# LIF steps of a spiking attention block on VectorE, done in two column halves where little else is due

## The chip, the cores and the metric

One Trainium2 chip, one of its cores. The metric is the device time of one launch in microseconds (us), the median of several runs. The kernel before takes 480.38 us (three runs: 480.36, 480.38 and 481.53). VectorE is DVE in the profile, TensorE is PE (its weight loads PEld), ScalarE is ACT, GpSimd is POOL, SyncE is SP.

## The reference

x has shape (T, B, N, C) = (4, 32, 49, 128) in float32. The block is a spiking attention with a residual, and then a mixture of experts (8 experts, 2 for each token, hidden size 512) with a residual. What the change touches is the LIF neuron of the attention, which runs over the leading axis of 128 images as a recurrence:

```
def step(v, x):
    h = v + (x - v) * sg
    s = atan_spike(h - V_TH)          # 1.0 where h >= 1
    v_new = h * (1.0 - s)
    return (v_new, s)
q = qkv(Wq, wq); k = qkv(Wk, wk); v = qkv(Wv, wv)      # each is lif(xf @ W.T)
y = lif(attention(q, k, v), wa)
out = lif(y @ Wp.T + bp, wp)
```

Here `lif` for q, k, v and for the output scans an axis of T*B = 128 steps of N*C = 49 x 128 values; the scan for y has 4 steps. The output LIF depends on y, y depends on q, k and v of the same image, and each LIF state depends on the image before.

## The kernel before

The channel lies on the 128 partitions. The 128 images are done in 16 blocks of 8 (`SB`), one block in a **slot**. Slot s does q, k and v of block s, and, from slot 3 (`LAG`) on, the output LIF of block s - 3 in the same instructions: the tile `H_all` (three buffers, `h` of a slot) has four groups of 49 columns for each image, for q, k, v and output. A step of the recurrence is three VectorE instructions over all groups at once, each of which needs the one before:

- L1267: `h = U + h`, where ScalarE has put sg * x (L660 for q, k, v; L657 for the output) into `h` beforehand;
- L1277: `VV = (h < 1) * h`;
- L1285: `U = VV * OM`, with `OM` = 1 - sg, the decayed state for the next image.

A step is 196 columns wide from slot 3 on (four groups), 147 in slots 0 to 2 (three), and 49 in slots 16 to 18, where only the output is left (L1269 in place of L1267, no L1285). Each of the three instructions waits on a semaphore for the end of the one before (`steps.wait(m)`), since the next instruction reads what this one writes. At the end of a slot L1295 turns the block's `h` into spikes (and L1300 the output's).

**What else VectorE does in the steps.** A slot has 24 points, three for each step, one behind each of the three instructions. At each point `norm_stage` and `gate_stage` issue what is due there: statistics and scale of a layer norm (L811 to L890, L831 for the row statistics), the residual (L897), the choice and the ranks of experts (L924 to L998), at point 10 in certain slots `first_share` (L911, which waits for PE's products at L1459), and at points 12 to 14 the LIF of y (`spike_y`, L856 to L870), which waits for a DMA that brings y back transposed. The slots that have norms, choices or ranks are set by the tables `norm1_slot`, `norm2_slot` and `share1_slot`: the norms stand in slots 0, 2, 4, 7, 9, 11 (first) and 6, 8, 11, 13, 15, 17, 19 (second), `first_share` in slots 0, 1, 3, 5, 9, 10, 12.

**What waits for VectorE and what it waits for.** The spikes of slot s (L1295) let PE turn k and v (L1405) in slot s + 1; ScalarE copies them (L666), PE forms k times v (L1415), then, in a slot with `first_share`, the logits (L1459), on which VectorE waits at point 10 of that slot. PE takes its work in a written order, so in slots behind one with a first norm the turning of the normalised tokens (L1374, which needs ScalarE's L637) stands ahead of L1405. The output's spikes (L1300) let PE turn them (L1437) for the residual L897. From slot 16 on the first pieces of the expert phase are done between the steps, and behind slot 20 VectorE, ScalarE and PE do the 56 pieces of 256 rows (L1513 to L1529 on PE, L1086 to L1115 on VectorE).

The slots as the profile has them (from the first L1267 of each): slot 1 starts at 27.3 us, 2 at 37.9, 3 at 49.4, 4 at 63.1, 5 at 75.3, 6 at 86.5, 7 at 101.0, 8 at 114.0, 9 at 129.0, 10 at 145.6, 12 at 177.0, 14 at 206.7, and the last steps with q, k and v end at 231.1.

Of the kernel before, what the change touches and what calls it, by code (L numbers as in the profile page):

```python
# [5 lines left out]
ALU = mybir.AluOpType  # L6
# [25 lines left out]
def metaformer_block(nc, x, Wq, Wk, Wv, Wp, bp, lif_w, Wg, W1, b1, W2, b2, out):  # L32
    T, B, N, C = x.shape
    TB = T * B
    E, _, HID = W1.shape
    HB = HID // 128
    HEADS = 8
# [8 lines left out]
    SB = 8  # L46
    BLOCKS = TB // SB
    BC = SB * N
    LAG = 3
    Y_BEHIND = 2  # L50
# [6 lines left out]
    CHOOSE_FROM = 11  # L57
    SHARE1_AT = 10
    YROWS = BC + -BC % 16
    Y_AT = 4  # L60
    RESIDUAL_AT, STATS_AT, NORM_AT, SPREAD_AT = 1, 2, 6, 13
# [21 lines left out]
    B1_SLOT = 4  # L83
# [20 lines left out]
    STEP_AT = {(16, 20): 0, (17, 9): 1, (17, 15): 2, (17, 21): 3, (18, 9): 4, (18, 15): 5, (18, 21): 6,  # L104
               (19, 9): 7, (19, 15): 8, (19, 21): 9}
# [46 lines left out]
    share1_slot = {}  # L152
# [7 lines left out]
    def gate_group(slot, behind):  # L160

        return [g for g in range(GATES) if norm2_slot[g] + behind == slot]

    def norms(slot):

        return ([(0, g) for g in range(G) if norm1_slot[g] == slot]
                + [(1, g) for g in range(GATES) if norm2_slot[g] == slot])
# [37 lines left out]
    with ctx:  # L205
        def sb(name, shape, dt=F32):
            return ctx.enter_context(nc.sbuf_tensor(name, shape, dt))
# [13 lines left out]
        U = sb("U", [128, 4, N])  # L221
        VV = sb("VV", [128, 4, N])
        OM = sb("OM", [128, 4, N])
# [21 lines left out]
        osg = sb("osg", [128, 5])  # L245
# [547 lines left out]
        def _(v):  # L793
            steps = Steps(v, dve)
            do = steps.mark
# [3 lines left out]
            def chain(ins):  # L799
                steps.wait(do(ins))  # L800
# [28 lines left out]
            def row_stats(rows):  # L829
                for k in rows:  # L830
                    row_stats_step[0] = do(v.bn_stats(stats[:, k, :], X[:, k, :]))  # L831
# [179 lines left out]
            def gate_stage(slot, point):  # L1011
# [10 lines left out]
                if slot == B1_SLOT and point == SHARE1_AT:  # L1022
                    v.wait_ge(b1_turned, 1)
                    v.tensor_copy(b1c[:], PS[:, GATE_BANK, 0:E * HB]).then_inc(b1_copied, 1)

            def first_norm():

                v.wait_ge(x_in[0], 16)
                row_stats(range(R))
                for stage in range(6):  # L1030
                    norm_stats(0, 0, stage)
                v.wait_ge(lw_exp, 1)
                chain(v.tensor_scalar(osg[:], sg[:], 1.0, None, ALU.add))
                do(v.tensor_copy(y_fires[:], osg[:, 3:4]))
                chain(v.reciprocal(sg[:], osg[:]))
                chain(v.tensor_scalar(osg[:], sg[:], -1.0, 1.0, ALU.mult, ALU.add))
                v.wait_ge(w_in, 16 * 7)
                v.tensor_tensor(bsg[:], bp_c[:], sg[:, 4:5], ALU.mult).then_inc(sg_ready, 1)
                norm_spread(0, 0, 0)
                norm_spread(0, 0, 1)  # L1040
                for k in range(R):
                    m = v.tensor_scalar(XN[:, k, :], X[:, k, :], ln[:, 0, 0, k:k + 1], ln[:, 0, 5, k:k + 1],
                                        ALU.subtract, ALU.mult)
                    if k < R - 1:
                        do(m)
                m.then_inc(xn_ready, 1)
# [209 lines left out]
            for slot in range(END):  # L1256
                if slot == BLOCKS:
                    early_pieces()
                if slot < SLOTS:
                    lo = 0 if slot < BLOCKS else 3  # L1260
                    hi = 4 if slot >= LAG else 3
                    h, cur = H[slot % 3], slice(lo, hi)
                    last = ("qkv", 3, slot - LAG, 0) if slot >= LAG else ("qkv", 2, slot, 0)
                    v.wait_ge(ring_copied, item_rank[last] + 1)
                    for st in range(SB):
                        if slot < BLOCKS:
                            m = do(v.tensor_tensor(h[:, cur, st, :], U[:, cur, :], h[:, cur, st, :], ALU.add))  # L1267
                        else:
                            m = do(v.scalar_tensor_tensor(h[:, 3, st, :], VV[:, 3, :], osg[:, 4:5], h[:, 3, st, :],  # L1269
                                                          ALU.mult, ALU.add))  # L1270
                        y_turn = st == Y_AT and 0 <= slot - Y_BEHIND < BLOCKS
                        norm_stage(slot, 3 * st)
                        gate_stage(slot, 3 * st)
                        if y_turn:
                            spike_y(slot - Y_BEHIND, 0)
                        steps.wait(m)
                        m = do(v.scalar_tensor_tensor(VV[:, cur, :], h[:, cur, st, :], 1.0,  # L1277
                                                      h[:, cur, st, :], ALU.is_lt, ALU.mult))
                        norm_stage(slot, 3 * st + 1)
                        gate_stage(slot, 3 * st + 1)  # L1280
                        if y_turn:
                            spike_y(slot - Y_BEHIND, 1)
                        steps.wait(m)
                        if slot < BLOCKS:
                            m = do(v.tensor_tensor(U[:, cur, :], VV[:, cur, :], OM[:, cur, :], ALU.mult))  # L1285
                        norm_stage(slot, 3 * st + 2)
                        gate_stage(slot, 3 * st + 2)
                        if y_turn:
                            spike_y(slot - Y_BEHIND, 2)
                        steps.wait(m)  # L1290
                    if slot < BLOCKS:
                        if slot >= 2:
                            v.wait_ge(y_done, slot - 1)
                        out_s = spikes[slot % 2][:, :, :, 0:N]
                        m = v.tensor_scalar(out_s, h[:, 0:3, :, :], 1.0, None,  # L1295
                                            ALU.is_ge)
                        m.then_inc(block_done, 1)
                    if slot >= LAG:
                        ob = slot - LAG
                        m = v.tensor_scalar(osp[:, BC * ob:BC * ob + BC],  # L1300
                                            h[:, 3].rearrange("p s n -> p (s n)"), 1.0, None, ALU.is_ge)
                        m.then_inc(osp_ready, 1)
                        if slot >= BLOCKS:
                            v.wait_ge(osp_ready, ob + 1)
                            v.sem_inc(block_done, 1)
                else:
                    for point in range(3 * SB):
                        norm_stage(slot, point)
                        gate_stage(slot, point)
                if slot == 0:  # L1310
                    split_wp()
# [304 lines left out]
```

## Time and profile before

| | |
|---|---|
| median of 3 runs | 480.38 us |
| span of the profiled execution | 478.7 us |
| time outside the span, median less span | 1.7 us |
| instructions | 9842, of them 1299 on VectorE |
| VectorE busy | 366.6 us, 77% of the span |
| PE busy, PE weight loads busy | 341.7 us, 285.6 us |
| stretch of slots 0 to 15 | 17.2 to 231.1 us |

The profile is of one execution; its first part are busy times of engines, its second the span in 40 slices of 12 us with the busy tenths of each engine and the clock that TensorE was granted. In rows of the timeline the first number is the start in us, the second the duration; in brackets stands how long the engine had been idle and for what it waited. The distance between the starts of two instructions says more here than their durations: instructions on VectorE can overlap, the next starting while the one before still runs out.

### The profile page before, as it was taken

The numbers are of one execution on the slowest core, as the hardware profiler recorded it, in microseconds if no ns is written. First come the engines' busy times: TensorE is split into PE (matmuls) and PEld (weight loads), VectorE is DVE, ScalarE is ACT, GpSimd is POOL, SyncE is SP. The second block draws the span as 40 slices with busy tenths as digits, with TensorE's granted clock in tenths as the row PEclk, the third lists the DMA queues.
The fourth block names the chain that finished last, engine by engine and source line by source line (L and its number), as shares of the span: only waits on it lengthen the run. The fifth ranks groups of instructions, "written<-read, shape, count | busy, mean of one in ns | idle before, by whom it ended". The sixth has DMA issues, their size and how long they took to land.

```text
span 478.7 us, 9842 instructions
## 1 busy us (share of the span) xinstructions
PE 341.7 (71%) x2628; PEld 285.6 (60%) x2628; DVE 366.6 (77%) x1299; ACT 289.7 (61%) x685; POOL 220.9 (46%) x239
## 2 busy tenths in 40 slices
PE   2665956557459537753258988979999999999860
PEld 2342624324246324422147877878999899999860
DVE  5688799999978988999978787765555655699652
ACT  3476567476655464653649568645666566797641
POOL 5000000027276006647174677777777556566460
PEclk9966577775765855675569999999999999999995
DMA  5921011012121111423242224423333225655815
GB/s 158 292 66 26 9 25 18 14 25 68 36 54 53 19 18 47 113 83 111 75 116 68 73 75 126 134 77 86 100 86 94 74 76 166 214 143 155 252 44 154
DMA packets 62229, 43.38 MB, mean 91 GB/s; under 512 B 29137, under 2 KB 56825, under 8 KB 62176
## 3 DMA queue, kind: packets, MB, share of 16 engines
q1 hardware_dynamic: 53728, 28.85, 23.4%
q0 software_dynamic: 6720, 12.97, 8.7%
q10 hardware_dynamic: 1728, 0.94, 0.7%
q8 instruction: 23, 0.38, 0.3%
q14 instruction: 30, 0.25, 0.2%
HBM read 22.09 MB, written 19.91 MB: 88 GB/s over the span
## 4 chain that ended last, share of the span: by engine, by line
DVE 41%; PE 36%; DMA 6%; issue 6%; ACT 5%; DVEq 2%; SPq 1%; ACTq 1%; POOL 0%; POOLq 0%
PE PS L1529 13%; DVE U L1285 6%; DVE VV L1277 6%; DVE H_all L1267 6%; PE PS L1513 4%; PE PS L1514 4%; PE PS L1515 4%; PE PS L1383 3%; DVE stats L831 3%; PE PS L1459 3%; DMA H_all<-by_token 2%; DMA rows_in<-by_expert 2%; DVE spikes L1295 2%; ACT XN L637 2%; PE PS L1498 2%
## 5 line engine op out<-in xcount | busy, mean ns | idle before, releaser
L593 POOL DMA_INDIRECT by_expert<-XG,place x98 | 99.6, 1017 | 184.5 <-DVE place L992 156.4
L578 POOL DMA_INDIRECT by_token<-osp,target x112 | 115.0, 1027 | 60.9 <-issue 60.3
L715 ACT ACTIVATE hid<-PS,b1c 128x256 f32<-128x256 f32 x224 | 87.9, 475 | 54.7 <-PE PS L1515 53.7
L1529 PE MATMUL PS<-W_s,hid 128*128 x896 | 108.8, 275 | 0.0
L1529 PEld LDWEIGHTS PS<-W_s,hid 128*128 128x128 f32 x896 | 104.6, 192 | 0.0
L1513 PE MATMUL PS<-rows_high,w_high 128*128 128x256 f32 x224 | 68.6, 306 | 9.5 <-DVE rows_low L1099 6.9
L1514 PE MATMUL PS<-rows_low,w_high 128*128 128x256 f32 x224 | 63.6, 284 | 0.0
L1515 PE MATMUL PS<-rows_high,w_low 128*128 128x256 f32 x224 | 63.3, 283 | 0.0
L1383 PE MATMUL PS<-xT,wT 128*128 128x392 f32 x96 | 60.4, 760 | 0.7 <-ACT xT L648 0.7
L1115 DVE TENSOR_TENSOR osp<-PS,b2b 128x256 f32<-128x256 f32 x56 | 23.7, 423 | 38.6 <-PE PS L1529 38.1
L1277 DVE SCALAR_TENSOR_TENSOR VV<-H_all 128x196 f32<-128x196 f32 (+2 forms) x152 | 50.0, 329 | 2.9
L1267 DVE TENSOR_TENSOR H_all<-U,H_all 128x196 f32<-128x196 f32 (+1 forms) x128 | 44.9, 351 | 7.0 <-ACT H_all L660 4.3
L1513 PEld LDWEIGHTS PS<-rows_high,w_high 128*128 128x128 f32 x224 | 43.0, 192 | 12.0 <-DVE rows_low L1099 10.4
L1285 DVE TENSOR_TENSOR U<-VV,OM 128x196 f32<-128x196 f32 (+1 forms) x128 | 44.8, 350 | 2.5
L660 ACT ACTIVATE H_all<-PS,sg 128x392 f32<-128x392 f32 x48 | 27.9, 598 | 25.5 <-PE PS L1383 25.2
L1514 PEld LDWEIGHTS PS<-rows_low,w_high 128*128 128x128 f32 x224 | 43.1, 193 | 0.0
L1515 PEld LDWEIGHTS PS<-rows_high,w_low 128*128 128x128 f32 x224 | 43.0, 192 | 0.0
L666 ACT ACTIVATE KVT<-PS 128x1024 bf16<-128x1024 bf16 x16 | 16.4, 1024 | 42.3 <-PE PS L1405 42.3
L1086 DVE TENSOR_TENSOR w_low<-xT,w_high 128x512 fp32r<-128x512 f32 x56 | 38.9, 695 | 1.4 <-issue 1.4
L706 ACT ACTIVATE w_high<-xT 128x512 fp32r x56 | 35.4, 632 | 6.6 <-issue 2.7
L1094 DVE CAST rows_high<-PS 128x256 fp32r<-128x256 f32 x56 | 23.7, 423 | 18.8 <-PE PS L1515 10.4
L679 ACT ACTIVATE KV<-PS,mask 128x128 bf16<-128x128 f32 x128 | 34.8, 383 | 1.5 <-PE PS L1415 1.4
(193 smaller groups left out, 537.8 us busy)
## 6 DMA issues: line engine op xcount, KB each, us to landing
rows_in<-by_expert SPq DMA_DIRECT2D x56, 130.0 KB
H_all<-by_token SPq DMA_DIRECT2D x4, 896.0 KB, 7.3
X<-in_x SPq DMA_DIRECT2D x7, 448.0 KB, 6.3
out<-X SPq DMA_DIRECT2D x6, 448.0 KB, 4.1
xT<-in_L_ffn_W SPq DMA_DIRECT2D x4, 512.0 KB
by_token<-osp,target POOLq DMA_INDIRECT x112
xT<-by_token SPq DMA_DIRECT2D x2, 896.0 KB, 10.4
y_rows<-y_cols SPq DMA_DIRECT2D x16, 98.0 KB, 4.3
```

The lines of the kernel that those rows point to most:

```text
L578: pool.indirect_dma_start(by_token, bass.IndirectOffsetOnAxis(ap=target[b][:, a:a + 1], axis=0), rows_out[b][:, a, :], None, bounds_check= ...
L593: pool.indirect_dma_start(by_expert, bass.IndirectOffsetOnAxis(ap=place[g % SENDING][:, k, r:r + 1], axis=0), XG[g % SENDING][:, r, :], No ...
L715: nc.scalar.activation(hid[b][:, hb, :], PS[:, UP_BANK + hb, 0:ROWS], ACT.Gelu, bias=b1c[:, bass.ds(e * HB + hb, 1)]).then_inc(gelu_done, 1)
L1086: v.tensor_tensor(w1_low[b % 2][:], w1, w1_high[b % 2][:].bitcast(F32), ALU.subtract)
L1267: m = do(v.tensor_tensor(h[:, cur, st, :], U[:, cur, :], h[:, cur, st, :], ALU.add))
L1277: m = do(v.scalar_tensor_tensor(VV[:, cur, :], h[:, cur, st, :], 1.0, h[:, cur, st, :], ALU.is_lt, ALU.mult))
L1285: m = do(v.tensor_tensor(U[:, cur, :], VV[:, cur, :], OM[:, cur, :], ALU.mult))
L1383: pe.matmul(bank[:, 0:BC], wT[:, w, :], xT[:, BC * b:BC * b + BC], start=True, stop=True).then_inc(ring_done, 1)
L1513: pe.matmul(PS[:, UP_BANK + hb, 0:ROWS], high, rows, start=True, stop=False)
L1514: pe.matmul(PS[:, UP_BANK + hb, 0:ROWS], high, rows_l, start=False, stop=False)
L1515: pe.matmul(PS[:, UP_BANK + hb, 0:ROWS], low, rows, start=False, stop=True).then_inc(up_done, 1)
L1529: m = pe.matmul(PS[:, down_bank(j), a * 128:a * 128 + 128], hid[b % 2][:, hb, a * 128:a * 128 + 128], w2_rows[:, bass.ds(first * HB * C + ...
```

## The change

A step is done in two column halves where at most one other VectorE operation is due in its three points, and only in slots 0 to 15. `also_due` counts what is due, `in_halves` says whether. The halves are q and k (98 columns) and v and output (98 columns; in slots 0 to 2 v alone, 49 columns). Each of L1267, L1277 and L1285 becomes two instructions, one for each half, and each half waits only for its own half of the instruction before. In a run of such steps the wait at the end of a step goes too, and the next step's first half waits for the first half of `U`. Where a step in halves is followed by one that is whole, by the end of the slot, or by a different cut, both halves are waited for.

```diff
+            def also_due(slot, point):
+
+                n = 0
+                for phase, g in norms(slot):
+                    n += point == RESIDUAL_AT or STATS_AT <= point < NORM_AT + 6
+                    n += SPREAD_AT <= point < SPREAD_AT + 2 + phase
+                n += len(gate_group(slot, 1)) * (point < 6)
+                n += len(gate_group(slot, 0)) * (point >= CHOOSE_FROM)
+                n += point == SHARE1_AT and (slot in share1_slot.values() or slot == B1_SLOT)
+                n += (slot, point) in STEP_AT
+                n += point // 3 == Y_AT and 0 <= slot - Y_BEHIND < BLOCKS
+                return n
+
+            def in_halves(slot, st):
+
+                return slot < BLOCKS and sum(also_due(slot, 3 * st + i) for i in range(3)) <= 1
...
+                    parts = [cur]
                     for st in range(SB):
-                        if slot < BLOCKS:
-                            m = do(v.tensor_tensor(h[:, cur, st, :], U[:, cur, :], h[:, cur, st, :], ALU.add))
...
+                        held = parts
+                        parts = [slice(lo, 2), slice(2, hi)] if in_halves(slot, st) else [cur]
+                        if st and held != parts:
+                            steps.wait(max(reset))
+                            reset = [max(reset)] * len(parts)
+                        added, cleared = [], []
+                        for i, part in enumerate(parts):
+                            if st and len(parts) > 1:
+                                steps.wait(reset[i])
+                            if slot < BLOCKS:
+                                added.append(do(v.tensor_tensor(h[:, part, st, :], U[:, part, :], h[:, part, st, :],
+                                                                ALU.add)))
...
-                        steps.wait(m)
-                        m = do(v.scalar_tensor_tensor(VV[:, cur, :], h[:, cur, st, :], 1.0,
-                                                      h[:, cur, st, :], ALU.is_lt, ALU.mult))
+                        for part, mark in zip(parts, added):
+                            steps.wait(mark)
+                            cleared.append(do(v.scalar_tensor_tensor(VV[:, part, :], h[:, part, st, :], 1.0,
+                                                                     h[:, part, st, :], ALU.is_lt, ALU.mult)))
...
-                        steps.wait(m)
-                        if slot < BLOCKS:
-                            m = do(v.tensor_tensor(U[:, cur, :], VV[:, cur, :], OM[:, cur, :], ALU.mult))
+                        reset = []
+                        for part, mark in zip(parts, cleared):
+                            steps.wait(mark)
+                            if slot < BLOCKS:
+                                mark = do(v.tensor_tensor(U[:, part, :], VV[:, part, :], OM[:, part, :], ALU.mult))
+                            reset.append(mark)
...
-                        steps.wait(m)
+                        if len(parts) == 1 or st == SB - 1:
+                            steps.wait(max(reset))
```

Worked out from the tables, the steps in halves are (steps are numbered 0 to 7): slots 0, 2, 4, 7 and 9: steps 5 to 7; slot 1: all eight; slots 3, 5 and 10: 0 to 3 and 5 to 7; slots 12 and 14: 2, 3 and 5 to 7. These are 54 steps, 14 of them 147 columns wide and 40 of them 196. In 49 nothing else is due; in five, step 3 of slots 1, 3, 5, 10 and 12, `first_share` (L911) is. Every instruction keeps its place in VectorE's order relative to all others; 162 instructions are added.

## Rows read from the trace of the kernel before

**Rows 1.** The page: span, VectorE's busy time, and TensorE's clock in 40 slices.

```profile
span 478.7 us, 9842 instructions
PE 341.7 (71%) x2628; PEld 285.6 (60%) x2628; DVE 366.6 (77%) x1299; ACT 289.7 (61%) x685; POOL 220.9 (46%) x239
PEclk9966577775765855675569999999999999999995
```

**Rows 2.** The page, chain that ended last: shares of the span by engine.

```profile
DVE 41%; PE 36%; DMA 6%; issue 6%; ACT 5%; DVEq 2%; SPq 1%; ACTq 1%; POOL 0%; POOLq 0%
```

**Rows 3.** Timeline of VectorE: a wide step of slot 5 with nothing else due.

```profile
76.50 0.36 DVE L1267 TENSOR_TENSOR H_all<-U,H_all 128x196 f32<-128x196 f32 x1
76.89 0.36 DVE L1277 SCALAR_TENSOR_TENSOR VV<-H_all 128x196 f32<-128x196 f32 x1
77.29 0.36 DVE L1285 TENSOR_TENSOR U<-VV,OM 128x196 f32<-128x196 f32 x1
```

**Rows 4.** Timeline of VectorE: a step 147 columns wide, slot 1.

```profile
35.12 0.31 DVE L1267 TENSOR_TENSOR H_all<-U,H_all 128x147 f32<-128x147 f32 x1
35.47 0.31 DVE L1277 SCALAR_TENSOR_TENSOR VV<-H_all 128x147 f32<-128x147 f32 x1
```

**Rows 5.** VectorE's groups by form: the smallest width (mean ns last but one field).

```profile
L1277 DVE SCALAR_TENSOR_TENSOR VV<-H_all 128x49 f32<-128x49 f32 x24 | 5.0, 208 | 0.3
```

**Rows 6.** Timeline of VectorE: a next instruction that waits for nothing, engine not drained.

```profile
66.43 0.34 DVE L1267 TENSOR_TENSOR H_all<-U,H_all 128x196 f32<-128x196 f32 x1
66.69 0.16 DVE L811 TENSOR_TENSOR ln<-stats 128x7 f32<-128x7 f32 x1
...
40.90 0.30 DVE L1267 TENSOR_TENSOR H_all<-U,H_all 128x147 f32<-128x147 f32 x1
41.11 0.17 DVE L811 TENSOR_TENSOR ln<-stats 128x7 f32<-128x7 f32 x1
```

**Rows 7.** The same, behind an instruction that had waited for its predecessor's end.

```profile
105.06 0.36 DVE L1277 SCALAR_TENSOR_TENSOR VV<-H_all 128x196 f32<-128x196 f32 x1
105.34 0.17 DVE L813 TENSOR_TENSOR ln<-stats 128x7 f32<-128x7 f32 x1
```

**Rows 8.** Timeline of PE, slot 0's end and slot 1, and VectorE's L911 behind it.

```profile
26.46 1.73 PE L1374 MATMUL PS<-identf,XN 128*128 128x128 f32 x7 [6.17 <-ACT XN L637]
28.34 1.01 PE L1405 MATMUL PS<-identb,spikes 128*128 128x128 bf16 x8
30.79 1.73 PE L1459 MATMUL PS<-Wg_c,xT 128*128 128x8 f32 x14
32.56 0.22 DVE L911 TENSOR_TENSOR below<-PS,ln 128x56 f32<-128x56 f32 x1
```

**Rows 9.** Timeline of VectorE and PE: point 10 of slots 3, 10 and 12.

```profile
53.08 3.15 PE L1459 MATMUL PS<-Wg_c,xT 128*128 128x8 f32 x14
56.27 0.22 DVE L911 TENSOR_TENSOR below<-PS,ln 128x56 f32<-128x56 f32 x1 [2.50 <-PE PS L1459]
...
151.70 0.22 DVE L911 TENSOR_TENSOR below<-PS,ln 128x56 f32<-128x56 f32 x1 [1.69 <-PE PS L1459]
...
184.49 0.22 DVE L911 TENSOR_TENSOR below<-PS,ln 128x56 f32<-128x56 f32 x1 [1.74 <-PE PS L1459]
```

**Rows 10.** Timeline of VectorE and PE: slot 5 up to L911.

```profile
75.33 1.01 PE L1405 MATMUL PS<-identb,spikes 128*128 128x128 bf16 x8 [0.30 <-DVE spikes L1295]
77.89 1.73 PE L1459 MATMUL PS<-Wg_c,xT 128*128 128x8 f32 x14
79.28 0.36 DVE L1277 SCALAR_TENSOR_TENSOR VV<-H_all 128x196 f32<-128x196 f32 x1
79.65 0.22 DVE L911 TENSOR_TENSOR below<-PS,ln 128x56 f32<-128x56 f32 x1
```

**Rows 11.** Timeline of PE: its first work in slots 8 and 10.

```profile
114.13 1.04 PE L1437 MATMUL PS<-identb,osp 128*128 128x128 bf16 x8 [0.44 <-DVE osp L1300]
...
145.61 1.01 PE L1405 MATMUL PS<-identb,spikes 128*128 128x128 bf16 x8 [0.30 <-DVE spikes L1295]
```

More of the change, by code:

```diff
@@ L1264, in _ @@
                     v.wait_ge(ring_copied, item_rank[last] + 1)
+                    parts = [cur]
                     for st in range(SB):
-                        if slot < BLOCKS:
-                            m = do(v.tensor_tensor(h[:, cur, st, :], U[:, cur, :], h[:, cur, st, :], ALU.add))
-                        else:
-                            m = do(v.scalar_tensor_tensor(h[:, 3, st, :], VV[:, 3, :], osg[:, 4:5], h[:, 3, st, :],
-                                                          ALU.mult, ALU.add))
+                        held = parts
[10 more added lines that the diff above has]
+                                                                ALU.add)))
+                            else:
+                                added.append(do(v.scalar_tensor_tensor(h[:, 3, st, :], VV[:, 3, :], osg[:, 4:5],
+                                                                       h[:, 3, st, :], ALU.mult, ALU.add)))
                         y_turn = st == Y_AT and 0 <= slot - Y_BEHIND < BLOCKS
```

## The prediction, made before the changed kernel had run

> **What bounds the kernel now.** I read the profile's page first. VectorE is busy in 77% of the span [rows 1] and carries the largest share of the chain that ended last, 41%, ahead of PE's 36% [rows 2]. The slots stand in the first half of the span, and there VectorE's LIF steps are that chain. So I read its timeline step by step. The reader should look at starts: in a wide step (196 columns) with nothing else due, each instruction lasts 0.36 us and the next starts 0.39 to 0.40 after it [rows 3]. A step takes three such distances, 1.19 us. In a step of 147 columns an instruction lasts 0.31 and the distance is 0.35 [rows 4], a step 1.05.
>
> Then I looked for instructions that wait for nothing. L811 starts 0.26 us behind a 196-column L1267, which still runs until 0.34, and 0.21 behind a 147-column one that runs until 0.30 [rows 6]. Behind an instruction that had itself waited, the distance is 0.28 [rows 7]. So a dependent instruction costs some 0.12 us more than an independent one of the same width, and this gap is what halves can fill. Where another operation is due, it already sits in the gap, so the change splits only steps without (49) or with one (5).
>
> Last I read where VectorE waits for others inside the slots, since a gain ahead of such a wait is lost. These waits are at L911: 2.50 us in slot 3, 1.69 in slot 10, 1.74 in slot 12 [rows 9]. In slots 1 and 5 VectorE hardly waits, but L911 starts within 0.04 us of the end of PE's products (30.79 + 1.73 and 32.56 [rows 8]; 77.89 + 1.73 and 79.65 [rows 10]), so it can't come earlier there either.
>
> **The change, part by part.** *Distance of the halves.* No row shows a 98-column instruction of this kind. The distance falls by 0.05 us with 49 columns [rows 6], so by that slope a 98-column half is followed after 0.16, and, from the distance 0.28 [rows 7], after 0.18. In a run of halves each starts while the one before still runs, as in [rows 6], so I take 0.165 and keep 0.16 and 0.18 as the ends. A 49-column half is then followed after 0.115 (0.11 to 0.13).
>
> The Trainium skill, page "VectorE: DVE Perf Modes", section "The TRN2 errata", gives a fixed 58 cycles and one for each column at 0.96 GHz: 162 ns for 98 columns, 271 for 196, near to [rows 6]. By it the sum below would be about 4.1 us in place of 3.9.
>
> *Do the halves wait?* A half lasts 0.26 by the same slope (0.36 less twice 0.05) and its successor could start at 0.30, with the 0.04 between end and start [rows 3]. Its successor comes two distances later, at 0.33, so it doesn't wait. The added waits on semaphores are therefore met; behind them in VectorE's queue stands only the other half. A wide step in halves is 6 x 0.165 = 0.99, a saving of 0.20. At the end of a run of such steps the last half must be waited for: 0.30 - 0.165 = 0.135 is lost once. A run of three saves 0.60 - 0.135 = 0.47, a run of two 0.27. With 147 columns the two halves (98 and 49) are issued in 0.28, less than the 0.30 that the wider one needs, so the distance is 0.30 in place of 0.35. There the end costs 0.165 + 0.21 + 0.04 - 0.30 = 0.115 (0.21 is the 49-column instruction [rows 5]).
>
> *Steps with `first_share`.* The two U halves behind L911 are followed, in slots 3, 5, 10 and 12, by the whole step 4, which waits for both: 0.165 + 0.30 in place of 0.395, a loss of 0.07.
>
> *What reaches the end.* Slot by slot, what VectorE gains:
> - Slot 0: nothing. L1405 follows PE's own L1374 (26.46 + 1.73) directly [rows 8], and no DVE gain moves L911 of slot 1.
> - Slot 1: steps 0 to 3 lie ahead of L911 and give nothing. Behind it stand 13 distances of 0.05, 0.65, less the end's 0.115: 0.53.
> - Slot 2 and steps 0 to 3 of slot 3: nothing, VectorE waits 2.50 us at L911 for a chain that began in slot 2 ahead of the halved steps. Steps 5 to 7 of slot 3: 0.47 - 0.07 = 0.40.
> - Slot 4: a run of three, but PE was idle only 0.30 ahead of slot 5's L1405 [rows 10] and carries the chain to L911. So 0.30.
> - Slot 5: steps 0 to 3 nothing, then 0.40.
> - Slot 7: 0.47, capped at the 0.44 that PE is idle ahead of L1437 [rows 11], on which slot 8's residual waits.
> - Slot 9: capped by PE's 0.30 [rows 11].
> - Slots 10 and 12: what lies ahead of L911 is covered by the waits of 1.69 and 1.74, then 0.40 each.
> - Slot 14: no wait for PE; a run of two and one of three, 0.27 + 0.47 = 0.74.
>
> Sum: 0.53 + 0.40 + 0.30 + 0.40 + 0.44 + 0.30 + 0.40 + 0.40 + 0.74 = 3.91 us. With 0.16 as the distance the same list gives 4.4, with 0.18 it gives 1.9. Were nothing absorbed, 40 wide and 14 narrow steps in 16 runs would give some 8 us; half of it goes into the waits at L911. After slot 15 the chain starts from VectorE's last spikes, and everything behind it is handed on relative to them, so I price that part at nothing. No DMA, no work of another engine is added; y's way through the DMA queues starts from PE's query products, not from the steps of its own slot, and it has lain ready before point 12, so it covers a slot that is shorter by half a microsecond. If it did not, `spike_y` would be the next wait.
>
> The profiled execution has a span of 478.7 us, the median is 480.38; I subtract from the median, since the 1.7 outside the span don't change: 480.38 - 3.9 = 476.5.
>
> **The rivals.** *1. A floor (slower).* The halves might not be issued faster than some fixed time for each instruction, with its own wait and semaphore increment. For three wide steps the break-even is 18 distances less one plus 0.30 against 3 x 1.19: a distance of 0.192 us. The shortest shown for this kind is 0.21, at 147 columns [rows 6]. If 98 columns take that too, a run of three loses 0.21 + 0.09 = 0.30, slot 1 loses 0.07 at each of its 24 distances, 1.7, and the slots together lose about 5 us: 485.5. Against it: from 196 to 147 columns the distance fell in full proportion. Chance 0.06.
>
> *2. No overlap of halves.* If each half started only when the one before has ended, at 0.26 + 0.26 for a pair, a wide step would be 1.56 and a narrow one 1.41, each 0.36 longer. In slots 3, 10 and 12 the waits at L911 would swallow the early steps; the others add up: 12 steps in slots 0 and 1 less 0.8 of PE's own lateness there (3.2), three steps in each of 3, 4, 7, 9, 10 and 12 (6.5), seven in 5 (2.5), five in 14 (1.8), with the ends unchanged some 14 us: 494.5. The rows speak against it, since L811 starts 0.08 us ahead of L1267's end [rows 6]. Chance 0.03.
>
> This is how the same page of the Trainium skill reads in "The DRAIN you can't avoid": the next operation doesn't start until the pipe is empty, and the number of operations, not of semaphores, should be kept low. The trace differs from it [rows 6, 7].
>
> *3. PE's clock in the products ahead of L911.* PE is granted one of two levels (1.2 or 2.4 GHz), and the same 14 products take 1.73 us in slots 1 and 5 and 3.15 in slot 3 [rows 8 to 10], while the granted clock changes from slice to slice all through the slots [rows 1]. A shift by fractions of a microsecond can move them to the other level, 1.42 us each. Both at the lower clock: 476.5 + 2.8 = 479.3, within 0.3% of before. Chance 0.10. One of the stretches at 1.2 GHz (slots 3, 9, 10, 12) raised to 2.4: 475.1, two: 473.7. Chance 0.10.
>
> *4. More is absorbed.* A chain that I don't see as near (y's return, ScalarE's copies of the next `h`) holds the end of the slots, and only slot 14 and half of slot 1 pay: 1.0 us, 479.4. No idle time of VectorE on such a wait stands next to the halved steps. Chance 0.05.
>
> That the change does less than it says I leave out: the predicates give 54 steps, and the starts would show it.
>
> **How the numbers follow.** The forecast, 476.5, has 0.66, with its own range 476.0 to 478.5 from the two ends of the distance. What a measurement of this kernel can tell from no change is about 0.3%, 1.44 us. Faster by more than that: 0.64 of the forecast, 0.10 of the clock in favour, 0.03 where only one stretch drops, and 0.01 of case 4, 0.78. Slower: 0.04 of the floor and 0.03, 0.07. The rest, 0.15, is within. The range must hold 8 in 10: from 474.6 (the upper end with one stretch raised) to 479.5 (rivals 3 and 4).
>
> **What would show it.** Right: in the changed profile a wide step alone shows six instructions of 98 columns lasting about 0.24 to 0.26 us, with starts 0.16 to 0.17 apart; L911 in slots 1 and 5 stays within 0.1 us of where PE's products end and now shows waits of VectorE, of half a microsecond and more; the waits in slots 3, 10 and 12 grow by 0.6 to 1.3; the last spikes of slot 15 come 3.9 us earlier, and the time from there to the end is unchanged. Wrong: starts over 0.19 apart; L1459 of 3.15 us in slot 1 or 5; a new wait at L864 or at a slot's first L1267; or an early end of slot 15 that the expert phase gives back.

## The result and the profile after

| | before | changed |
|---|---|---|
| median (15 runs each) | 482.04 us | 477.81 us |
| ratio, 95% interval | | 0.9916 (0.9895 to 0.9937) |
| span of the profiled execution | 478.7 us | 474.5 us |

The change takes off 0.84%, 4.0 us of the 480.38 that the prediction started from (3.0 to 5.0 by the interval); 3.9 were forecast. Single runs of the kernel before lie between 480.4 and 483.8 us and of the changed one between 475.0 and 481.9, which matters below. The forecast time, 476.5, is 1.3 us under the median of 477.81, mostly since the fifteen runs of the kernel before have their median 1.7 us above the three that the forecast started from. The profiled execution is 4.2 us shorter. The size of the forecast gain is right, but not its make-up: in the profiled executions, one of each kernel, VectorE's own share is 2.5 us, and TensorE's clock in one slot gave 1.4.

The profile's page of the changed kernel, busy times and chain:

```profile
span 474.5 us, 10016 instructions
PE 340.7 (72%) x2628; PEld 284.2 (60%) x2628; DVE 365.6 (77%) x1461; ACT 289.6 (61%) x685; POOL 239.8 (51%) x239
...
PE 41%; DVE 36%; issue 7%; DMA 7%; ACT 5%; DVEq 2%; SPq 1%; POOL 0%; POOLq 0%; ACTq 0%
```

VectorE has its 162 further instructions (1461) and is busy as long as before, 365.6 us. Busy time doesn't show the gain, since overlapped time counts once. The chain has moved from VectorE to PE: 36% and 41%, the reverse of [rows 2].

The timeline of VectorE in the changed kernel, slot 5, steps 2 to 4 (x2 means both halves, the duration runs from the first's start to the second's end):

```profile
76.74 0.42 DVE L1294 TENSOR_TENSOR H_all<-U,H_all 128x98 f32<-128x98 f32 x2
77.08 0.42 DVE L1306 SCALAR_TENSOR_TENSOR VV<-H_all 128x98 f32<-128x98 f32 x2
77.42 0.42 DVE L1316 TENSOR_TENSOR U<-VV,OM 128x98 f32<-128x98 f32 x2
77.77 0.42 DVE L1294 TENSOR_TENSOR H_all<-U,H_all 128x98 f32<-128x98 f32 x2
78.11 0.42 DVE L1306 SCALAR_TENSOR_TENSOR VV<-H_all 128x98 f32<-128x98 f32 x2
79.64 0.22 DVE L911 TENSOR_TENSOR below<-PS,ln 128x56 f32<-128x56 f32 x1 [1.10 <-PE PS L1492]
79.77 0.42 DVE L1316 TENSOR_TENSOR U<-VV,OM 128x98 f32<-128x98 f32 x2
80.22 0.37 DVE L1294 TENSOR_TENSOR H_all<-U,H_all 128x196 f32<-128x196 f32 x1
```

and the same kernel's groups by form:

```profile
L1294 DVE TENSOR_TENSOR H_all<-U,H_all 128x98 f32<-128x98 f32 x94 | 20.6, 254 | 0.3
```

A pair of halves takes 0.34 us, one half 0.17, against 0.40 for the whole instruction [rows 3]; a wide step is 77.77 - 76.74 = 1.03 us, down from 1.19. A half lasts 0.254 us, so each starts while the one before still runs. And L911 in step 3 of slot 5, which started 0.03 us behind the end of PE's products before, stands at 79.64, as before at 79.65 [rows 10]: all that VectorE had gained by then became a wait of 1.10.

Where did the 4.2 us come from? The starts of the spikes' instruction at the end of each slot (L1295 before, L1328 after), read from the timelines:

| end of slot | before | changed | earlier by |
|---|---|---|---|
| 1 | 37.20 | 36.86 | 0.34 |
| 3 | 62.15 | 61.80 | 0.35 |
| 4 | 74.35 | 73.73 | 0.62 |
| 5 | 85.53 | 85.21 | 0.32 |
| 6 | 100.04 | 100.06 | -0.02 |
| 8 | 128.06 | 127.92 | 0.14 |
| 9 | 144.64 | 144.11 | 0.53 |
| 10 | 158.02 | 157.57 | 0.45 |
| 11 | 174.86 | 174.12 | 0.74 |
| 12 | 190.82 | 188.22 | 2.60 |
| 14 | 217.20 | 214.18 | 3.02 |
| 15 | 231.07 | 228.10 | 2.97 |

The expert phase adds the rest: its first output piece comes 2.9 us earlier, the last but two 3.9, and VectorE's waits for the gathered rows at the end are 9.9 us in sum in place of 10.8.

The jump is in slot 12. Its products ahead of L911 and L911 itself, in the timeline of the changed kernel:

```profile
180.44 1.73 PE L1492 MATMUL PS<-Wg_c,xT 128*128 128x8 f32 x14
...
182.20 0.22 DVE L911 TENSOR_TENSOR below<-PS,ln 128x56 f32<-128x56 f32 x1 [0.32 <-PE PS L1492]
```

Before, L911 came at 184.49 behind a wait of 1.74 [rows 9], and the 14 products took 3.15 us as in slot 3, at a granted clock of 0.50, which is the level of 1.2 GHz. Now the granted clock is 1.00, 2.4 GHz: 3.15 - 1.73 = 1.42 us.

### The profile page after: what moved, and what is told of

The parts are those of the page before. It is cut to its first block, busy times and chain, and to the rows that moved or that the text cites. A ratio compares the mean times of both kernels' runs of the same rounds, so it can differ in the third digit from the quotient of the medians.

```text
span 474.5 us, 10016 instructions
## 1 busy us (share of the span) xinstructions
PE 340.7 (72%) x2628; PEld 284.2 (60%) x2628; DVE 365.6 (77%) x1461; ACT 289.6 (61%) x685; POOL 239.8 (51%) x239
## 4 chain that ended last, share of the span: by engine, by line
PE 41%; DVE 36%; issue 7%; DMA 7%; ACT 5%; DVEq 2%; SPq 1%; POOL 0%; POOLq 0%; ACTq 0%
PE PS L1562 13%; PE PS L1416 5%; DVE U L1316 5%; DVE VV L1306 5%; DVE H_all L1294 4%; PE PS L1546 4%; PE PS L1547 4%; PE PS L1548 4%; DVE stats L831 3%; ACT XN L637 3%; PE PS L1492 3%; PE PS L1407 2%; DMA H_all<-by_token 2%; DMA rows_in<-by_expert 2%; DVEq L1098 2%
## 5 line engine op out<-in xcount | busy, mean ns | idle before, releaser
L593 POOL DMA_INDIRECT by_expert<-XG,place x98 | 115.6, 1180 | 165.6 <-DVE place L992 137.5
L578 POOL DMA_INDIRECT by_token<-osp,target x112 | 118.0, 1053 | 57.0 <-issue 56.4
L1416 PE MATMUL PS<-xT,wT 128*128 128x392 f32 x96 | 60.9, 766 | 0.7 <-ACT xT L648 0.7
L1306 DVE SCALAR_TENSOR_TENSOR VV<-H_all 128x98 f32<-128x98 f32 (+3 forms) x206 | 53.1, 279 | 1.0
L1294 DVE TENSOR_TENSOR H_all<-U,H_all 128x98 f32<-128x98 f32 (+3 forms) x182 | 48.1, 289 | 6.1 <-ACT H_all L660 4.5
L1316 DVE TENSOR_TENSOR U<-VV,OM 128x98 f32<-128x98 f32 (+3 forms) x182 | 48.2, 289 | 0.8
L660 ACT ACTIVATE H_all<-PS,sg 128x392 f32<-128x392 f32 x48 | 28.1, 596 | 24.8 <-PE PS L1416 24.4
```

Source lines behind the costliest of these rows:

```text
L578: pool.indirect_dma_start(by_token, bass.IndirectOffsetOnAxis(ap=target[b][:, a:a + 1], axis=0), rows_out[b][:, a, :], None, bounds_check= ...
L593: pool.indirect_dma_start(by_expert, bass.IndirectOffsetOnAxis(ap=place[g % SENDING][:, k, r:r + 1], axis=0), XG[g % SENDING][:, r, :], No ...
L1294: added.append(do(v.tensor_tensor(h[:, part, st, :], U[:, part, :], h[:, part, st, :], ALU.add)))
L1306: cleared.append(do(v.scalar_tensor_tensor(VV[:, part, :], h[:, part, st, :], 1.0, h[:, part, st, :], ALU.is_lt, ALU.mult)))
L1316: mark = do(v.tensor_tensor(U[:, part, :], VV[:, part, :], OM[:, part, :], ALU.mult))
L1416: pe.matmul(bank[:, 0:BC], wT[:, w, :], xT[:, BC * b:BC * b + BC], start=True, stop=True).then_inc(ring_done, 1)
```

## The experiments

Each kernel was timed in five rounds against the kernel before; ratios are to it.

**Halves only behind first_share, and only ahead of it.**

```diff
+                ahead = slot in (1, 3, 5, 10, 12) and st < 4
-                return slot < BLOCKS and sum(...) <= 1
+                return slot < BLOCKS and not ahead and sum(...) <= 1
```

The second kernel has `ahead` in place of `not ahead`.

> The change without the 18 halved steps that lie ahead of first_share in their slot (steps 0 to 3 of slots 1, 3, 5 and 10, steps 2 and 3 of slot 12); 36 steps stay in halves. Theory (a gain ahead of L911 is lost because VectorE waits there for PE): as the changed kernel, 0.992 of before within what the clock scatters (0.988 to 0.995); VectorE's waits at L911 back near the 7.3 us of before. Rival (all halved steps pay alike, and the waits only hide part): a third of the gain goes, 0.995 or more.

> Only the 18 steps ahead of first_share are in halves, all others whole. Theory (absorbed at L911): 1.000 of before, within 0.003; waits of VectorE at L911 longer by 0.4 to 1.1 us in slots 1, 3, 5 and 10, about 10 us in sum against 7.3, and VectorE busy some microseconds less or alike. Rival (they pay): 0.996 or less. The starts of halves 0.17 us apart in both.

Measured: 0.9937 (0.9912 to 0.9962) behind it, 1.0005 (0.9978 to 1.0033) ahead of it. The second is plain: the 18 early steps alone buy nothing that stands out, at most 1.1 us by the interval, where by themselves they save some 2.2 (14 wide ones 0.16 each and 4 narrow ones 0.15, less 0.13 at each of five ends). All waits of VectorE at L911, in the kernel with early halves only:

```profile
DVE below L911 <- PE PS L1493: 9.5, 6, 3.0
```

and the same row of the kernel before:

```profile
DVE below L911 <- PE PS L1459: 7.3, 4, 2.5
```

(us in total, number of waits, the longest.) The sum grew by 2.2 us: VectorE arrives earlier and waits longer. The first kernel's interval overlaps with the changed kernel's; that it is 0.2% behind can't be told from nothing. In its profile VectorE waits 8.8 us at L911, not near the 7.3 that I had expected: in slot 5 the 14 products ran at the lower clock (3.15 us), L911 came there 1.76 us later than before and waited 2.16, while in slot 12, with products of 1.73, it didn't wait.

**first_share moved to point 20**, in the changed kernel and in the one before:

```diff
-    SHARE1_AT = 10
+    SHARE1_AT = 20
```

> The changed kernel with first_share (and b1's copy) moved from point 10 to point 20 of its slot, so that PE's products are done before VectorE asks for them. Theory (about half of the halves' 8 us goes into waits at L911): these waits nearly vanish (under 1 us in sum from 9.5), and the time falls by 5 to 8 us below the changed kernel, to 0.976 to 0.982 of before. Rival (the waits are only moved: the next slot's start, L881 or PE's L1438 holds the slot): the waits at L911 go, others grow by as much, and the time stays at 0.990.

> The kernel before with first_share moved to point 20 alike, no halves. Theory: the 5.9 us of waits at L911 in slots 3, 10 and 12 and part of the 1.35 in slot 9 go, 0.987 of before (0.984 to 0.991); set against the changed kernel with the same move, the halves are then worth 5 to 7 us instead of 4. Rival (waits only moved): 1.000 of before, and the halves worth the same 4 us as at point 10.

Measured: 0.9727 (0.9683 to 0.9772) with halves, median 468.8 us, and 0.9844 (0.9803 to 0.9886) without, 475.0. The halves are worth 6.1 us here instead of 4, and the kernel with them is faster than the 0.976 to 0.982 that I had expected. In the profile with halves no wait at L911 is left; what VectorE still waits for in the slots are these:

```profile
DVE H_all L1294 <- ACT H_all L660: 4.8, 1, 4.8
DVE ln L881 <- ACT ln L624: 4.2, 3, 3.5
DVE X L897 <- PE PS L1470: 2.2, 4, 0.7
DVE H_all L1294 <- ACT H_all L657: 2.0, 3, 1.1
```

Some of the 9.5 us came back, as 0.7 more in waits at L881 and 0.9 more in waits for ScalarE's L657 than in the changed kernel, but most did not. So the waits were not merely moved, and the theory that a good part of the halves' saving goes into L911 holds. What VectorE waits for in the slots is nearly alike in the profile without halves (L881 4.8 us, L660 4.8). In these two profiles the slots end 6.4 us apart (225.65 and 219.29 us for slot 15's spikes), against 3.0 with first_share at point 10. This is the best kernel of the study.

**All 128 steps in halves.**

```diff
-                return slot < BLOCKS and sum(...) <= 1
+                return slot < BLOCKS
```

> Every step of slots 0 to 15 in halves, 128 of 128, whatever else is due. Theory (halves fill the gap behind a dependent instruction; where other operations already sit in it there is nothing to fill, and three more instructions cost 0.06 us each and more): the 74 further steps cost 0.1 us each or so, some 5 to 8 us of it on the path, so 1.003 to 1.009 of before, slower than the changed kernel by 5 to 8 us. Rival (a half is cheaper wherever it stands): 0.985 of before or less. Rival that the limit of one other operation makes no difference: 0.992.

Measured: 1.0105 (1.0072 to 1.0138), worse than I expected. The first step of slot 7 in its timeline, where ranks and statistics are due:

```profile
101.78 0.42 DVE L1294 TENSOR_TENSOR H_all<-U,H_all 128x98 f32<-128x98 f32 x2
102.12 0.21 DVE L976 TENSOR_TENSOR gate<-PS,filled 128x56 f32<-128x56 f32 x1
102.25 0.42 DVE L1306 SCALAR_TENSOR_TENSOR VV<-H_all 128x98 f32<-128x98 f32 x2
102.59 0.21 DVE L980 TENSOR_TENSOR gate<-gate 128x56 f32<-128x56 f32 x1
102.71 0.42 DVE L1316 TENSOR_TENSOR U<-VV,OM 128x98 f32<-128x98 f32 x2
```

and in the kernel before:

```profile
101.00 0.36 DVE L1267 TENSOR_TENSOR H_all<-U,H_all 128x196 f32<-128x196 f32 x1
101.27 0.21 DVE L976 TENSOR_TENSOR gate<-PS,filled 128x56 f32<-128x56 f32 x1
101.39 0.36 DVE L1277 SCALAR_TENSOR_TENSOR VV<-H_all 128x196 f32<-128x196 f32 x1
101.67 0.21 DVE L980 TENSOR_TENSOR gate<-gate 128x56 f32<-128x56 f32 x1
101.79 0.36 DVE L1285 TENSOR_TENSOR U<-VV,OM 128x196 f32<-128x196 f32 x1
```

From one LIF instruction to the next it is 0.46 to 0.47 us with halves; with the same small operations between whole instructions it was 0.39 to 0.40, as in a step with nothing else. So a small operation is free in the gap and costs 0.12 behind two halves.

**Quarters.** One group of 49 columns at a time, in the same 54 steps:

```diff
-                        parts = [slice(lo, 2), slice(2, hi)] if in_halves(slot, st) else [cur]
+                        parts = [slice(i, i + 1) for i in range(lo, hi)] if in_halves(slot, st) else [cur]
```

> The same 54 steps, but one group of 49 columns at a time: four instructions for one (three in slots 0 to 2). Theory (an instruction costs a fixed 0.06 to 0.07 us and 1.04 ns for each column in such a run, and no step gets below what it issues): starts 0.11 to 0.12 us apart, a wide step 1.34 to 1.44 us against 1.03 in halves and 1.19 whole; 1.005 to 1.018 of before. Rival (the gap is what counts, the number of instructions doesn't): starts under 0.09 apart, as fast as halves, 0.992.

Measured: 1.0204 (1.0173 to 1.0236). The timeline, slot 4's last steps:

```profile
77.13 0.56 DVE L1316 TENSOR_TENSOR U<-VV,OM 128x49 f32<-128x49 f32 x4
77.61 0.56 DVE L1294 TENSOR_TENSOR H_all<-U,H_all 128x49 f32<-128x49 f32 x4
78.09 0.56 DVE L1306 SCALAR_TENSOR_TENSOR VV<-H_all 128x49 f32<-128x49 f32 x4
78.58 0.55 DVE L1316 TENSOR_TENSOR U<-VV,OM 128x49 f32<-128x49 f32 x4
```

Four take 0.48 us, 0.12 each. With 0.17 at 98 columns this gives 0.05 for 49 columns and a fixed 0.07 for each instruction, so a step in quarters is 1.45 us. The loss, 2%, is at or over the upper end of the 0.5 to 1.8% that I had expected. Two things stand in the profile: steps ahead of L911, free as long as they are short, come onto the path (VectorE's waits there shrink to 5.2 us), and the 14 products took 3.15 us in slots 1 and 5 in place of 1.73. How much each adds is not separated.

**PE kept busy.** Behind the query products of each slot 12 idle products, and 20 at the end of slots without token turns, in the changed kernel, in the one before, and with first_share late:

```diff
+            def keep_busy(n):
+                for _ in range(n):
+                    pe.matmul(PS[:, KV_BANK, 0:128], identb[:], identb[:], start=True, stop=True)
```

> The changed kernel with 12 idle products (128 columns, bf16, into a bank whose values are used up) behind the query products of each slot and 20 at the end of slots without token turns, which keeps PE's granted clock up in its idle time. Theory (part of the profiled gain, the 1.4 us in slot 12, and the scatter of the runs are PE's clock in the products ahead of L911): granted clock of the stretch from 16 to 232 us up from 0.66 to over 0.85, L1459's 14 products at 1.73 us in all of slots 1, 3, 5, 9, 10 and 12, 4 to 8 us faster than the changed kernel, and the runs closer together. Rival (the clock doesn't matter there, waits are of other chains): within 0.3% of the changed kernel, or slower by the products' own time.

> The kernel before with the same idle products. Theory: faster than before by 4 to 8 us alike; with the clock the same in both, the halves' own share shows as the difference to the changed kernel with idle products, 3.0 to 4.0 us by the starts measured (0.17 us for each half), in the profile as well as in the medians. Rival (the clock's shift was a gain of the halves that goes with them): 2 us or less.

> The changed kernel with first_share at point 20 and the same idle products. Theory: with no wait at L911 left, PE's clock counts only at L881 (4.2 us of waits) and at the start of slots: 1 to 4 us faster than first_share at point 20 alone, 0.965 to 0.971 of before. Rival (PE no longer on the path at all): 0.973, or slower through the products' own time.

Measured: 0.9853 (0.9823 to 0.9883), 0.9920 (0.9886 to 0.9953) and 0.9747 (0.9720 to 0.9774). The granted clock between 16 and 232 us rose only from 0.66 to 0.76 with halves and 0.73 without, where I had expected over 0.85, and the 14 products still took 3.1 to 3.2 us in slots 5, 9 and 10. So the higher clock in all slots was not reached, and this pair doesn't hold it equal. Both kernels got some 3 us faster (to 475.2 us with halves and 478.5 without), under the 4 to 8 that I had expected, and the halves stay worth 3.3. With first_share late the idle products bring nothing, as the rival had it. In the changed kernel with idle products, slot 12:

```profile
178.31 1.73 PE L1492 MATMUL PS<-Wg_c,xT 128*128 128x8 f32 x14
180.07 0.22 DVE L911 TENSOR_TENSOR below<-PS,ln 128x56 f32<-128x56 f32 x1 [0.21 <-PE PS L1492]
```

and in the kernel before with them:

```profile
180.05 3.15 PE L1459 MATMUL PS<-Wg_c,xT 128*128 128x8 f32 x14
183.24 0.22 DVE L911 TENSOR_TENSOR below<-PS,ln 128x56 f32<-128x56 f32 x1 [1.75 <-PE PS L1459]
```

The same difference as without them: does it belong to slot 12's own halves, or to what is earlier?

**Halves only from slot 12 on, and only up to slot 10.**

```diff
-                return slot < BLOCKS and sum(...) <= 1
+                return 12 <= slot < BLOCKS and sum(...) <= 1
```

The second kernel has `slot <= 10` there.

> Halves only in slots 12 and 14 (10 of the 54 steps). Theory (VectorE's own gain behind L911 is 0.31 us in slot 12 and 0.54 in slot 14; the further 1.4 us that slot 12 gained in the changed kernel came from PE's 14 products there, 1.73 us in place of 3.15, because everything stood a fraction of a microsecond earlier): 0.85 us off, 0.998 of before, and L1459's products in slot 12 at 3.15 us as before. Rival (the 1.9 us of slot 12 belong to its own halves): 2.4 us off, 0.995, products at 1.73.

> Halves only in slots 0 to 10 (44 steps). Theory: VectorE's own gains of slots 1 to 10, 2.5 us, less what PE's clock takes back in slots 2, 5 and 6, plus 1.4 us in slot 12, where the products run at 1.73 us although no step of this slot is in halves: 2 to 3.5 us off, 0.993 to 0.996 of before. Rival (slot 12's gain is its own): products of slot 12 at 3.15, 0.5 to 1.5 us off, 0.997 to 0.999.

Measured: 0.9981 (0.9950 to 1.0011) and 0.9973 (0.9948 to 0.9997). The medians tell little apart; the profiles do. With halves from slot 12 on:

```profile
182.63 3.15 PE L1492 MATMUL PS<-Wg_c,xT 128*128 128x8 f32 x14
```

and up to slot 10:

```profile
178.64 1.73 PE L1492 MATMUL PS<-Wg_c,xT 128*128 128x8 f32 x14
180.40 0.21 DVE L911 TENSOR_TENSOR below<-PS,ln 128x56 f32<-128x56 f32 x1 [0.15 <-PE PS L1492]
```

The products of slot 12 run at the higher clock where no step of this slot is in halves, and at the lower where only it and slot 14 have them. So the 1.4 us belong to PE's clock, and not to slot 12's halves. With first_share at point 10, the faster products were there in every profile with the late halves of slots 0 to 10 (the changed kernel, this one, the one with halves behind first_share, the one with idle products) and in none without them (the kernel before, early halves only, the one before with idle products, this first one). But that is no rule of the halves: with first_share at point 20 it is the other way round (3.15 us with halves, 1.73 without), and with all steps in halves, where slot 12 starts later than before, the products took 3.16. VectorE's own gain from slot 12's start to its end is there as expected: the first of these kernels gains 0.30 us in slot 12 (from 1.32 behind to 1.02) and 0.54 in slot 14. The second kernel's median is a miss: I had expected 0.993 to 0.996, and 0.9973 lies where its rival stood, although the products were at 1.73 us. In its profiled execution slot 15 ends 4.5 us early and the kernel only 2.3; 1.6 of it went between 451 and 457 us, where PE was granted the lower level (0.50 from 451.5 to about 455), and 1.00 in the kernel before. What one profile shows of the clock thus need not hold for the median.

**PE's own wait behind the token turns taken away.** In the changed kernel PE still stood idle in front of slot 5's first transposition (timeline of PE):

```profile
72.95 1.73 PE L1407 MATMUL PS<-identf,XN 128*128 128x128 f32 x7 [2.04 <-ACT XN L637]
74.97 1.01 PE L1438 MATMUL PS<-identb,spikes 128*128 128x128 bf16 x8 [0.30 <-PE PS L1407]
```

The 0.30 that I had taken for a wait on VectorE [rows 10] is still there, though the spikes were ready by 74.51 (73.73 + 0.78). PE waits for its own last turn (`ring_done`) to tell ScalarE of it. I could have seen it in the kernel before, at the start of slot 3, where VectorE was early:

```profile
50.19 1.01 PE L1405 MATMUL PS<-identb,spikes 128*128 128x128 bf16 x8 [0.30 <-PE PS L1374]
```

The edit:

```diff
                     m.then_inc(ring_done, 1)
-                    if item == last_turn(w, b):
-                        pe.wait_ge(ring_done, n + 1)
-                        pe.sem_inc(xt_turned, 1)
...
-                if phase == 0:
-                    act.wait_ge(xt_turned, g)
+                if phase == 0 and g:
+                    act.wait_ge(ring_done, item_rank[last_turn(0, g - 1)] + 1)
```

> The changed kernel without PE's own wait behind the last token turn (L1409, L1410 there): ScalarE waits on the turn's semaphore itself. Theory (the 0.30 us that PE stands idle between the turns and L1438 is this wait and not one for VectorE, which is why the halves of slots 4 and 9 and most of slot 7 bought nothing): PE goes from the turns to L1438 with no idle time in slots 1, 3 and 5, and in slots 8 and 10 it waits, if at all, for VectorE; L911 comes 0.2 to 0.3 us earlier in slots 3, 5 and 10, 1.0 to 1.8 us less in all, 0.988 to 0.990 of before, unless the clock of a stretch changes. Rival (the 0.30 is the time of the spikes' semaphore or of the products' own issue): the idle time stays at 0.30 and the time at 0.992.

Measured: 0.9834 (0.9794 to 0.9874), median 473.5 us. PE's timeline, the same place:

```profile
72.73 1.27 PE L1407 MATMUL PS<-identf,XN 128*128 128x128 f32 x5
73.88 1.03 PE L1435 MATMUL PS<-identb,spikes 128*128 128x128 bf16 x8
```

The transposition follows the turns with no idle time. In slot 5 it now starts 0.05 us behind the end of the spikes (73.05 + 0.78), in slot 10 0.07 behind (143.55 + 0.78), so VectorE is no longer early there:

```profile
144.40 1.06 PE L1435 MATMUL PS<-identb,spikes 128*128 128x128 bf16 x8
146.90 1.73 PE L1489 MATMUL PS<-Wg_c,xT 128*128 128x8 f32 x14
```

The gain is larger than the 0.988 to 0.990 expected, and only part of it is accounted for: slot 10's products ran at 1.73 us in place of 3.15, but slot 5's at 3.15 in place of 1.73, so these two cancel. L911 gained 0.30 us in slot 1 and another 0.41 in slot 3, for which 0.2 to 0.3 were expected; the rest of the gain stays open. The pause and the clock are not separated by the medians, but the idle time was PE's own.

## Why the prediction was right, and where it wasn't

**The size of a halved step: right, a little too good.** The distance was taken as 0.165, it is 0.17, so a wide step is 1.03 for the forecast 0.99, and halves last 0.254 for 0.26. No half waits for its predecessor. The estimate by the Trainium skill's formula, 162 ns for 98 columns ("VectorE: DVE Perf Modes", "The TRN2 errata"), is 5% low here; for 49 columns it makes 111 ns, and 0.12 us was measured. For 196 columns it makes 265 ns, not the 271 of the prediction, and 0.26 us stands in [rows 6]. Slots 3, 5, 10 and 12 gained 0.30 to 0.31 from L911 to their spikes instead of 0.40 (in slot 3 56.27 to 62.15 before, 56.22 to 61.80 after), slot 14 0.54 instead of 0.74, slot 1 0.55 instead of 0.53. By the 0.17, a run of three saves 0.60 - 18 x 0.005 less the end, 0.38, which fits slots 7 and 9 (0.37 and 0.39); slot 4 shows 0.27. The prediction's own list gives 3.3 us with a distance of 0.17, so this term is 0.6 of what its sum has too much.

**What L911 absorbs: right.** Early steps alone gave 1.0005, and moving first_share raised the halves' worth from 4.0 to 6.1 us. The wait at L911 in slots 3 and 10 grew by 0.83 and 0.94 (to 3.33 and 2.63), and 0.77 and 1.10 us of wait appeared in slots 1 and 5. In slot 12 it was to grow too and fell from 1.74 to 0.32, since PE's products came to their end 2.3 us earlier.

**The step that failed: "PE was idle only 0.30 ahead of slot 5's L1405", read as room for VectorE's gain**, and so in slots 4 and 9 (0.30 each) and 7 (0.44). This idle time was PE's own wait for its last turn, and it vanished when that wait was taken away. In the kernel before, slot 4's spikes were ready at 75.13 us (74.35 + 0.78), and L1405 started at 75.33 [rows 10], 0.29 behind the end of the turns:

```profile
73.31 1.73 PE L1374 MATMUL PS<-identf,XN 128*128 128x128 f32 x7 [2.42 <-ACT XN L637]
```

So PE's own wait ended last, and nothing was VectorE's to give. In slot 10 it is the same (turns to 145.31, L1405 at 145.61, spikes ready at 145.42), and in slot 8 VectorE was the last by 0.14 us only. In the changed kernel slot 4's 0.27 and slot 9's 0.39 ended at L911 of the next slot, and of slot 7's 0.37 slot 8 gave back 0.21, as PE started there 0.11 earlier (114.02 for 114.13). VectorE's own share is therefore 0.55 + 0.30 + 0.31 + 0.16 + 0.31 + 0.31 + 0.54 = 2.48 (slots 1, 3, 5, 7, 10, 12 and 14), not 3.91.

**What made up for it: rival 3, PE's clock, in favour and against.** In favour it gave 1.42 us in slot 12 and 0.29 in slot 11, where the residual L897 no longer waits for PE's transposition. Before:

```profile
159.12 0.93 PE L1437 MATMUL PS<-identb,osp 128*128 128x128 bf16 x8 [3.34 <-DVE osp L1300]
160.14 1.22 DVE L897 TENSOR_TENSOR X<-PS,X 128x1024 f32<-128x1024 bf16 x1 [0.41 <-PE PS L1437]
```

and in the changed kernel:

```profile
158.69 0.62 PE L1470 MATMUL PS<-identb,osp 128*128 128x128 bf16 x8 [3.04 <-DVE osp L1333]
159.40 1.23 DVE L897 TENSOR_TENSOR X<-PS,X 128x1024 f32<-128x1024 bf16 x1
```

Against, it took smaller pieces that I hadn't priced, in the products on xT and wT (L1383 before, L1416 after). In slot 2 four of them took 2.98 us for 2.69, L881 waited 1.08, and 0.28 of slot 1's gain was lost. In slot 5 what stands ahead of L1492 took 0.35 longer (granted clock 0.51 for 0.65). In slot 6 four products took 2.96 us at a granted clock of 0.50, before 1.56 at 1.00:

```profile
91.36 1.56 PE L1383 MATMUL PS<-xT,wT 128*128 128x392 f32 x4
...
91.05 2.96 PE L1416 MATMUL PS<-xT,wT 128*128 128x392 f32 x4
```

which made a new wait of 0.26 at L881 and cost 0.34. From 2.48 + 1.42 + 0.29 less 0.28, 0.35, 0.34 and 0.21 by which slot 1's L911 came later at the outset (slot 0's already did), 3.01 is left; 2.97 was measured at slot 15. That a gain of 3.9 was forecast and 4.0 measured is therefore luck in good part: the terms that were too large were made up for by a clock that no term of the sum held.

**The tail.** That the time from slot 15 to the end is unchanged was off by 1.2 us in the profiled executions: 246.4 us from slot 15's spikes to the end for 247.7. This is within what this stretch varies by: in the fourteen profiles, whose kernels are alike behind slot 15, it lies between 245.8 and 250.2. So the 1.2 can't be put down to the change.

**Rivals 1 and 2** are excluded: a half takes 0.17, under the break-even of 0.192, and starts before the other ends. (Rival 2 counts 12 steps in halves in slots 0 and 1; they are 11, which its 3.2 us fits.) For rival 2 the prediction took only half of what the Trainium skill says ("VectorE: DVE Perf Modes", "The DRAIN you can't avoid"): the section goes on that a next operation that is not held (made to wait until all earlier ones have finished) starts earlier, and the trace agrees, with starts 0.17 us apart at 0.254 us each. The same page's advice to keep the number of operations low, not that of semaphores (it stands under "Rules for kernel authors"), does hold where the gap is already filled, as all-halves (1.0105) and quarters (1.0204) show. Rival 4 in its form (y's return, ScalarE's copies) wasn't seen.

## What to carry to other kernels

Splitting a chain of dependent VectorE instructions paid here where three things held: nothing else filled the gap behind each instruction (some 0.12 us), all parts of one together were issued in less time than the whole one needs before its successor can start (0.34 for two halves against 0.40; four quarters take 0.48), and no wait for another engine stood between the steps and the end. Look for that wait first: moving one operation that waited for PE by ten points gave 7 us by itself, more than the halves, and made the halves worth half as much again (6.1 us for 4.0 by the medians, 6.4 for 3.0 at slot 15 in the profiles). An idle time that a profile puts down to the engine you make faster may be the waiting engine's own: compare a place where that engine was surely early.

## What was unexpected in the hardware

TensorE's clock changed level all through the slots (granted 0.66 on the mean between 16 and 232 us), and slot 12's 14 products took 1.73 us in one profile and 3.15 in the next, with no change to them, where what stands ahead had moved by one or a few microseconds. One such step is as large as a third of the change's gain, and a likely reason (not shown) why runs of one kernel lie 3 to 7 us apart. Idle products raised the granted clock from 0.66 to 0.73 and 0.76 and brought about 3 us, but only as long as VectorE waited for PE's products.
